# Shared-expert tiles 12 to 15 kept in SBUF, modulation sums moved earlier, gathers reordered on GpSimd

**Profile.** How to read it: one execution, slowest core, us unless ns; L and a number is a source line. 1 busy time by engine, 2 the same in 40 slices (tenths; PEclk the granted TensorE clock), 3 DMA queues, 4 the chain that set the end, 5 groups by cost and what they waited for, 6 DMA issues and landing times.

```text
span 839.5 us, 14623 instructions; the slowest of 8 cores (825.0 to 839.5 us)
## 1 busy us (share of the span) xinstructions
PE 613.8 (73%) x4067; PEld 284.1 (34%) x4067; DVE 383.5 (46%) x590; ACT 321.6 (38%) x424; POOL 342.2 (41%) x404
## 2 busy tenths in 40 slices
PE   0332667388588788887787597819888799999983
PEld 0332232132232222232243253405434354444441
DVE  4244446368433667776287842203322333333332
ACT  0403234276476757776323222203222233333330
POOL 2000426205600123445005572203777766666654
PEclk9999859579779978787699799959999999999998
DMA  9996098946980197989878999963989978787876
GB/s 218 250 337 220 6 180 225 170 126 146 270 149 1 41 240 185 258 204 225 219 218 194 178 218 241 225 170 75 160 133 147 146 119 131 124 127 128 128 112 87
DMA packets 72617, 141.25 MB, mean 168 GB/s; under 512 B 9408, under 2 KB 36512, under 8 KB 72544
## 3 DMA queue, kind: packets, MB, share of 16 engines
q0 software_dynamic: 47040, 62.43, 51.7%
q1 hardware_dynamic: 24192, 77.61, 27.9%
q10 hardware_dynamic: 1312, 0.28, 0.2%
HBM read 130.57 MB, written 41.42 MB: 205 GB/s over the span
## 4 chain that ended last, share of the span: by engine, by line
DMA 31%; PE 29%; issue 15%; DVE 13%; ACT 6%; POOL 4%; ACTq 1%; DVEq 0%; POOLq 0%; SPq 0%
DMA y<-yb,idx_s 12%; DMA xg<-h_rows,idx_g 9%; PE sp L930 4%; DMA wq_in<-wq 4%; PE ps L951 4%; PE ps L887 3%; PE sp L1032 3%; DVE acc L1175 3%; DMA q_aug<-bbf 2%; ACT pT L1607 2%; POOL y L758 2%; DMA xg<-h_rows 2%; PE sp L1035 1%; PE ps L1025 1%; PE ps L1032 1%
## 5 line engine op out<-in xcount | busy, mean ns | idle before, releaser
L1607 ACT ACTIVATE pT<-sp 128x1024 bf16<-128x1024 f32 (+3 forms) x160 | 140.0, 896 | 106.2 <-PE sp L930 53.5
L758 POOL DMA_INDIRECT y<-yb,idx_s x78 | 123.3, 1580 | 78.0 <-DVE yb L1463 48.6
L1035 PE MATMUL sp<-w,xT 128*128 x624 | 149.9, 384 | 2.6 <-ACT xT L1634 1.5
L1445 DVE TENSOR_TENSOR act_s<-sp,silu_s 128x512 bf16<-128x512 f32 x55 | 38.0, 691 | 170.3 <-PE sp L1035 132.6
L1634 ACT COPY xT<-ps 128x1024 bf16<-128x1024 bf16 x55 | 55.7, 1012 | 127.4 <-PE ps L1025 119.1
L930 PE MATMUL sp<-q_aug,k_aug 64*128 64x512 bf16 (+3 forms) x320 | 66.9, 413 | 36.2 <-DMA q_aug<-bbf 26.6
L1648 ACT ACTIVATE silu_s<-sp 128x512 bf16<-128x512 f32 x55 | 32.8, 597 | 149.3 <-PE sp L1035 60.9
L1035 PEld LDWEIGHTS sp<-w,xT 128*128 128x128 bf16 x624 | 59.9, 99 | 70.6 <-issue 17.4
L1463 DVE SCALAR_TENSOR_TENSOR yb<-ps,w_slot,gbv 128x512 f32<-128x512 f32 x78 | 58.6, 751 | 52.7 <-PE ps L1035 38.8
L1035 PE MATMUL ps<-w,actT 128*128 x312 | 74.9, 384 | 1.1 <-ACT actT L1640 1.1
L951 PE MATMUL ps<-pT,va 128*32 128x512 bf16 (+3 forms) x320 | 66.2, 412 | 0.0
(11 more groups left out here) (204 smaller groups left out, 880.3 us busy)
## 6 DMA issues: line engine op xcount, KB each, us to landing
wm<-wmod SPq DMA_DIRECT2D x48, 512.0 KB, 10.0
xr<-x SPq DMA_DIRECT2D x16, 512.0 KB, 16.6
w<-w_up POOLq DMA_DIRECT2D x64, 128.0 KB
w<-w_down POOLq DMA_DIRECT2D x64, 128.0 KB
xw<-x SPq DMA_DIRECT2D x16, 512.0 KB, 7.9
y<-xw SPq DMA_DIRECT2D x16, 512.0 KB, 7.5
w<-w_gate POOLq DMA_DIRECT2D x64, 128.0 KB
yb<-y SPq DMA_DIRECT2D x10, 512.0 KB, 6.8
```

The costliest lines, as they stand in the source:

```text
L758: gpsimd.indirect_dma_start(dy_half[:, :], bass.IndirectOffsetOnAxis(ap=idx_s[:, dch, r:r + 1], axis=0), yb[:, t % 2, cols], None, compute ...
L1035: m = pe.matmul(dst, lhsT, w_k[k][:].rearrange("p a b -> p (a b)")[:, bass.ds(place, 512)], start=start, stop=stop)
L1607: act.activation(pT[:, u % 4, :, 0:w], sp[u % 2][:, :, 0:w], ACT.Exp).then_inc(a_exp, 1)
```

**Starting point.**

| what | value |
|---|---|
| median of 3 runs | 842.96 us (839.74 to 855.52) |
| profiled execution: its own time / its span | 841.08 us / 839.5 us |
| busy: PE, DVE, ACT, POOL | 613.8, 383.5, 321.6, 342.2 us |
| DMA moved | 141.25 MB, mean 168 GB/s |
| x1 tile stored (y<-xw) or loaded | 512.0 KB each, 7.5 us to landing for the store |
| weight pages (w<-w_gate, w_up, w_down) | 64 each, 128.0 KB each as written to SBUF |
| modulation sums, DVE acc L1175 | 42 of 1327 ns, 55.7 us |

**Reference program.**

```python
mod = (_silu(L0_c) @ L0_wmod).reshape(8, 6, 1, -1)
sa, ca, ga, sb, cb, gb = (mod[:, 0], mod[:, 1], mod[:, 2], mod[:, 3], mod[:, 4], mod[:, 5])
ga = (2 * (ga >= 0) - 1) * jnp.maximum(jnp.abs(ga), 0.25)      # gb likewise
h = _layernorm(x) * (1 + ca) + sa
x = x + ga * attention(h)          # causal, 8 heads, 2 kv groups, latent of 32
h = _layernorm(x) * (1 + cb) + sb
shared = silu(h @ W_shared_gate) * (h @ W_shared_up) @ W_shared_down       # 1024 -> 512 -> 1024
probs = softmax(h @ W_g); the top 2 of 8 experts of each row, weighted by probs
x = x + gb * (shared + sum over the chosen experts of silu(h @ W_gate[e]) * (h @ W_up[e]) @ W_down[e] * score)
```

**Patch.** The shared expert goes through the tiles in the order 0, 1, 12, 2, 13, 3, 14, 4, 15, 5 to 11. Tiles 12 to 15 ("kept") don't store x1, load it back or load h2 back: the down projection adds straight into the x1 buffer `xw`, and the gate and up matmuls take the router's transposed h2 `xTr` (four buffers in place of two, the new two in page 17). The shared gate and up weights, and the transposition of the loaded tiles, are rearranged to the router's order of columns. The post pieces of tiles 12 to 15 are spread over the first eight shared tiles, the router's steps go from t = 4..8 to t = 8..13, and the loads of experts 3 to 6 behind them: pages 22 and 5 at t = 8, pages 20, 21, 4 and 17 at t = 10 (page 17 had been loaded under the attention), the other eleven from t = 12. The shared pages 0 to 5 are loaded in the attention of chunk 2 in place of chunk 3. The modulation sums 3 and 5 are each done one chunk earlier. In the routed stage a gather is issued three slots ahead, behind the transposition and before the adds of the slot before, in place of two slots ahead at the head of a slot.

```diff
-SLOT = {t: t % 4 if t < 12 else t % 2 for t in range(NT)}
+ORDER = (0, 1, 12, 2, 13, 3, 14, 4, 15, 5, 6, 7, 8, 9, 10, 11)
+KEPT = tuple(t for t in range(NT) if ORDER[t] >= 12)
+LOADED = tuple(t for t in range(NT) if t not in KEPT)
+XT_NO = {t: sum(b <= t for b in LOADED) for t in range(NT)}
+XT_NO.update({t: len(LOADED) + t - NT + 1 for t in range(NT, NT + NR)})
+SLOT = {t: n % 4 if n < 8 else n % 2 for n, t in enumerate(LOADED)}
...
 def routed_tile(t):
-    s = []
-    if t + 2 < NT + NR:
-        s.append(("gat", t + 2))
-    s += [("g", t), ("at", t - 1), ("u2", t)]
+    s = [("g", t), ("at", t - 1), ("u2", t)]
     if t + 1 < NT + NR:
         s.append(("xt", t + 1))
+    if t + 3 < NT + NR:
+        s.append(("gat", t + 3))
     s.append(("dn", t - 1))
...
-    f = weave(prep_turn(1) + prep_project(1), sums[2] + rows[2] + fold)
-    f = with_weights(weave(f, prep_rows(2)), [("lwo", h) for h in range(8)] + loads((15, 16, 17), UPP) + loads((16, 17), LOW))
+    f = weave(prep_turn(1) + prep_project(1), sums[2] + rows[2] + fold + sums[3] + rows[3])
+    f = with_weights(weave(f, prep_rows(2)), [("lwo", h) for h in range(8)] + loads((15, 16), UPP) + loads((16, 17), LOW))
     s += merge(attention(0), f)
-    f = weave(prep_turn(2) + prep_project(2), sums[3] + rows[3] + sums[4] + rows[4])
+    f = weave(prep_turn(2) + prep_project(2), sums[4] + rows[4] + sums[5] + rows[5])
...
-    f = weave(prep_turn(3) + prep_project(3), sums[5] + rows[5])
-    f = with_weights(f, loads((12, 13, 14, 15), LOW) + loads((20, 21), LOW))
-    f += [("ldx", 0), ("ldx", 1)] + with_weights(post_run(range(0, 3)), loads((22, 23), LOW) + loads((6, 14), UPP))
+    f = prep_turn(3) + prep_project(3)
+    f = with_weights(f, loads((12, 13, 14, 15), LOW) + loads((20, 21), LOW) + loads((0, 1, 2), LOW))
+    f += [("ldx", 0), ("ldx", 1)] + with_weights(post_run(range(0, 3)), loads((22, 23), LOW) + loads((6, 14), UPP) + loads((3, 4, 5), LOW))
     s += merge(attention(2), f)
-    f = with_weights(post_run(range(3, 12)), loads(range(8), LOW) + loads((0,), UPP))
+    f = with_weights(post_run(range(3, 12)), loads((6, 7), LOW) + loads((0,), UPP))
...
-    rest = {n: [] for n in range(-1, NT)}
-    for n, i in enumerate(range(12, 16)):
-        for k in range(5):
-            rest[n - 1 + (k + 1) // 2 if k else n - 1] += post(i)[k]
+    tail = post_run(range(12, 16))
+    done = {n: tail.index(("rt", n)) + 1 for n in range(12, 16)}
+    rest = {-1: tail[:6], 0: tail[6:9], 1: tail[9:done[12]], 2: tail[done[12]:done[12] + 3], 3: tail[done[12] + 3:done[13]],
+            5: tail[done[13]:done[14]], 7: tail[done[14]:]}
     s += rest[-1]
     s.append(("xt", 0))
-    early = loads((20, 21, 22, 4, 5), UPP)
+    early = loads((22, 5), UPP)
+    kept = loads((20, 21, 4, 17), UPP)
     late = loads((7, 9, 10, 11, 18, 19, 8, 23, 1, 2, 3), UPP)
     for t in range(NT):
         s += shared_tile(t)
-        s += rest[t]
-        if t == 4:
+        s += rest.get(t, [])
+        if t == 8:
             s += [("s_a", 0), ("s_b", 0)] + early
-        if t == 5:
+        if t == 9:
             s += [("s_c", 0), ("s_d", 0)]
-        if t == 7:
+        if t == 12:
             s.append(("s_e", 0))
-        if t == 8:
+        if t == 13:
             s.append(("s_f", 0))
-        if t >= 8:
-            s += late[:7]
-            del late[:7]
-    s += [("gat", NT), ("gat", NT + 1), ("xt", NT)]
+        if t == 10:
+            s += kept
+        if t >= 12:
+            s += late[:9]
+            del late[:9]
+    s += late + [("gat", NT), ("gat", NT + 1), ("xt", NT), ("gat", NT + 2)]
...
-        xTr = [high("xTr%d" % k, [128, NDC, 128], BF16, 4, 2048 * k) for k in range(2)]
+        xTr = [high("xTr%d" % k, [128, NDC, 128], BF16, (4, 17)[k // 2], 2048 * (k % 2)) for k in range(4)]
...
                 def store_x1(i):
+                    if i >= 12:
+                        return
...
                 def store_y(t):
-                    k = SLOT[t]
+                    n = ORDER[t]
                     sync.wait_ge(v_y, 2 * (t + 1))
+                    if t in KEPT:
+                        sync.dma_start(out=dy[128 * n:128 * (n + 1), :], in_=xw[n % NX][:]).then_inc(d_x1[n % NX], 16)
...
-                    gpsimd.wait_ge(p_xt, t - 1)
+                    gpsimd.wait_ge(p_xt, XT_NO[max(t - 2, NT - 1)])
...
                 def x_transpose(t):
...
-                        m = pe.transpose(psb[4][:, 128 * dc:128 * (dc + 1)], rows[:, 128 * dc:128 * (dc + 1)], identb[:])
+                        cols = rows.rearrange("p (a k) -> p k a", k=8)[:, dc, :] if t < NT else rows[:, 128 * dc:128 * (dc + 1)]
+                        m = pe.transpose(psb[4][:, 128 * dc:128 * (dc + 1)], cols, identb[:])
...
+                def x_operand(t):
+                    return xTr[ORDER[t] % 4] if t in KEPT else xT[t % 2]
...
-                        m = expert_mm(t, ps[0][:, :], xT[t % 2][:, dc, :], dc, dc == 0, dc == NDC - 1)
+                        m = expert_mm(t, ps[0][:, :], x_operand(t)[:, dc, :], dc, dc == 0, dc == NDC - 1)
...
-                            row = y_rows[SLOT[t]][:, cols]
+                            row = xw[ORDER[t] % NX][:, cols] if t in KEPT else y_rows[SLOT[t]][:, cols]
```

More of the change, by code:

```diff
@@ L152, in merge @@
     return s
-SLOT = {t: t % 4 if t < 12 else t % 2 for t in range(NT)}
-EARLIER = {t: [b for b in range(t) if SLOT[b] == SLOT[t]] for t in range(NT)}
-USES = [sum(SLOT[t] == k for t in range(NT)) for k in range(4)]
+ORDER = (0, 1, 12, 2, 13, 3, 14, 4, 15, 5, 6, 7, 8, 9, 10, 11)
[4 more added lines that the diff above has]
+SLOT = {t: n % 4 if n < 8 else n % 2 for n, t in enumerate(LOADED)}
+EARLIER = {t: [b for b in LOADED if b < t and SLOT[b] == SLOT[t]] for t in LOADED}
+USES = [sum(SLOT[t] == k for t in LOADED) for k in range(4)]
 def shared_tile(t):
@@ L165, in shared_tile @@
     s.append(("u2", t))
-    if t + 1 < NT:
+    if t + 1 < NT and t + 1 in LOADED:
         s.append(("xt", t + 1))
@@ L169, in shared_tile @@
         s.append(("dn", t - 1))
[L170 to L175, removed]
+    if t in LOADED:
+        n = LOADED.index(t)
+        if n + 3 < len(LOADED):
+            s.append(("lh", LOADED[n + 3]))
+        if 0 < n < 8:
+            s.append(("ly", LOADED[n + 2]))
+        elif n in (9, 10):
+            s.append(("ly", LOADED[n + 1]))
     return s
 def routed_tile(t):
-    s = []
-    if t + 2 < NT + NR:
-        s.append(("gat", t + 2))
-    s += [("g", t), ("at", t - 1), ("u2", t)]
+    s = [("g", t), ("at", t - 1), ("u2", t)]
     if t + 1 < NT + NR:
         s.append(("xt", t + 1))
+    if t + 3 < NT + NR:
+        s.append(("gat", t + 3))
     s.append(("dn", t - 1))
@@ L231, in schedule @@
     s += [("pv", NU - 2), ("pv", NU - 1), ("nz", 3, 3), ("tail", 0)]
-    s += [("lh", 0), ("lh", 1), ("lh", 2), ("ly", 0), ("ly", 1), ("ly", 2)]
-    rest = {n: [] for n in range(-1, NT)}
-    for n, i in enumerate(range(12, 16)):
-        for k in range(5):
-            rest[n - 1 + (k + 1) // 2 if k else n - 1] += post(i)[k]
+    s += [("lh", t) for t in LOADED[:3]] + [("ly", t) for t in LOADED[:3]]
+    tail = post_run(range(12, 16))
+    done = {n: tail.index(("rt", n)) + 1 for n in range(12, 16)}
+    rest = {-1: tail[:6], 0: tail[6:9], 1: tail[9:done[12]], 2: tail[done[12]:done[12] + 3], 3: tail[done[12] + 3:done[13]],
+            5: tail[done[13]:done[14]], 7: tail[done[14]:]}
     s += rest[-1]
     s.append(("xt", 0))
-    early = loads((20, 21, 22, 4, 5), UPP)
+    early = loads((22, 5), UPP)
+    kept = loads((20, 21, 4, 17), UPP)
     late = loads((7, 9, 10, 11, 18, 19, 8, 23, 1, 2, 3), UPP)
@@ L572, in load_h2 @@
                     if EARLIER[t]:
-                        sync.wait_ge(p_xt, EARLIER[t][-1] + 1)
+                        sync.wait_ge(p_xt, XT_NO[EARLIER[t][-1]])
                     elif k < 2:
@@ L577, in load_h2 @@
                         sync.wait_ge(p_s, NU)
-                    sync.wait_ge(d_h2w[t % 2], 16 * (t // 2 + 1))
-                    sync.dma_start(out=h_rows[k], in_=d_h2[128 * t:128 * (t + 1), :]).then_inc(d_hg[k], 16)
+                    n = ORDER[t]
+                    sync.wait_ge(d_h2w[n % 2], 16 * (n // 2 + 1))
+                    sync.dma_start(out=h_rows[k], in_=d_h2[128 * n:128 * (n + 1), :]).then_inc(d_hg[k], 16)
                 def load_y(t):
@@ L588, in load_y @@
                         sync.wait_ge(p_pv, NU)
-                    sync.wait_ge(d_x1[t % NX], 16 * (t // NX + 1))
-                    sync.dma_start(out=y_rows[k], in_=dy[128 * t:128 * (t + 1), :]).then_inc(d_yl[k], 16)
+                    n = ORDER[t]
+                    sync.wait_ge(d_x1[n % NX], 16 * (n // NX + 1))
+                    sync.dma_start(out=y_rows[k], in_=dy[128 * n:128 * (n + 1), :]).then_inc(d_yl[k], 16)
                 def store_y(t):
-                    k = SLOT[t]
+                    n = ORDER[t]
                     sync.wait_ge(v_y, 2 * (t + 1))
```

(49 more changed lines are left out.)

**Estimate beforehand.** The prediction took the DMA engines as the limit behind the attention, up to the first routed gather. From 843 us it took 5 (traffic), 6 (gathers) and 1 (sums), giving 831 us, between 813 and 847.

**Outcome.** The edit cost 3.4% of the run time.

The changed kernel takes 870.01 us (median of 4 runs, 867.49 to 871.23) against 849.24 us for the kernel before in the same series (4 runs). The ratio is 1.034, with a 95% interval of 1.031 to 1.038: slower by about 29 us.

What follows compares the result with a forecast made beforehand.

Steps and rivals of the forecast that it cites:

- Five of 21 us are gained from the DMA traffic that is saved: Behind the attention, before the first routed gather: 5 MB less traffic, about 21 us at 242 GB/s, of which 5 us gained.
- Page 17 costs over 2 us: Behind the attention: page 17 is now loaded there too, 4 x 128 KB as written, over 2 us against the saving.
- The loads start some 15 us later, and the map later too: Shared stage: first weight loads start at the ninth tile, not the fifth, some 15 us later; the router's map comes later too.
- The worst case is 850 us, with the gather 15 us later: Before the routed stage: 68 loads don't fit, first gather 15 us later, 850 us; chance of over 2% slower 0.06.
- The moved modulation sums give 1 us: Attention: 10 us of DVE work moves from chunks 2 and 1 to earlier ones, 1 us gained.
- The earlier gathers give 6 us: Routed stage: gathers issued ahead of two scatter-adds come some 3 us earlier; 6 us gained of PE's 22.2 us wait.

**Why the prediction was wrong.**

The forecast was 831 us, between 813 and 847; measured were 870 us, slower by 3.4%. The main cause is in the shared stage: the weight loads of experts 3 to 6 start later, and the first gather of the routed stage is queued behind them. PE waited 47 us for it in place of 17 us (median of 8 cores), and the stretch from the first shared to the first routed matmul took 183.4 us in place of 152.5 us. Leaving out 44 of these loads let the routed stage begin 44.5 us earlier (one run), which shows that the wait is for them. In what follows, the map is the router's table of which row goes to which slot, behind which GpSimd issues most of the loads, and a page is a place in SBUF for weights.

**"Five of 21 us are gained from the DMA traffic that is saved."** This step failed, and turned the sign. The saving was priced at the rate of a full stretch (5 MB at 242 GB/s), but the four kept tiles are the 3rd, 5th, 7th and 9th of sixteen. Their results are stored at 440 to 497 us, and from 415 to 500 us the changed kernel's DMA engines are busy for only 0.44 to 0.46 of the time. A transfer left out there buys next to nothing, and the full stretch now has the loads and stores of other tiles in it. Two runs bear it out: with the router's steps early, the kernel that keeps the tiles needed 175.0 us from the first shared to the first routed matmul, and the kernel before with just the same 16 page loads late and no tile kept needed 171.4 us.

**"Page 17 costs over 2 us."** Only four added loads were priced. But keeping the tiles also holds pages 20, 21 and 4 until the kept tiles are done with them, so 60 loads in place of 44 come behind the router's work, at 1.0 us or more each (44.5 us for 44). Moving these 16 loads alone cost 18 to 19 us of the stretch, and 18 us of the time (ratio 1.021). No single part that a run shows is larger, and the diff had it in full view.

**"The loads start some 15 us later, and the map later too."** The mechanism was named, its size missed. The first loads went out at 474 us in place of 448 us, and the map was done at 530.3 us in place of 484.7. With the router's steps and all the loads behind them put late in the kernel before, the stretch took 19 us more and the kernel 16 us more (858.7 us). Put back early in the changed kernel, they gave 8.4 us of the stretch and 9 us of the time (861.1 us). The two delays don't add (19 and 19 us alone, 31 us together): both open the same hole in front of the same full stretch, and 12 of the 16 page loads were late in the run with the router late, too.

**"The worst case is 850 us, with the gather 15 us later."** This rival, loads that can't be fitted in before the routed stage, was the right one, with a chance of only 0.06 given to a loss of over 2%. The first routed matmul came 40 us later, 9 of them from the attention and 31 from the loads.

**"The moved modulation sums give 1 us."** They cost 9 to 11 us. They were counted as idle DVE time moved from one chunk to another, and what stands behind them in the order was not looked at. The scores of the attention's chunk 1 hang on projections that run under chunk 0 and whose copies DVE makes between the sums, and on PE a matmul that needs all eight sums stands ahead of more projections; PE waited 12.4 us at this and the matmul like it for the eight sums before. The step before the scores of chunk 1 (the exponential of its bound) came at 169.1 us in place of 158.3, and chunk 2, which lost its sums, ran hardly faster (55.5 us from this step to the next chunk's before, 54.8 us after). With the sums moved alone this step came at 171.3 us and the kernel took 858.3 us against 847.0 us (ratio 1.010, 1.002 to 1.019).

**"The earlier gathers give 6 us."** Right in kind, and too small: 10 us. With the order of the gathers changed alone the kernel took 832.8 us, ratio 0.988 (0.984 to 0.993). PE's waits for gathers in the routed stage fell only from 22.2 to 16.7 us in the profiles (slowest core of each), while DVE's for the adds rose from 9.5 to 71.5 us. So the sum of PE's own waits doesn't give the whole gain. Why it is twice the fall in this wait is not shown; a gather issued between two tiles' adds, and no longer after them, also shifts when GpSimd and the queue are free, and that wasn't measured apart.

Together: 31 (loads) + 9 (sums, at the start of the shared stage) - 11 (routed stage) is 29 us, as the ratio of 1.034 has it. How the 31 us are shared out depends on what is moved first: the late pages took 19 us with no tile kept (23 with four), which leaves 8 to 12 us to the late router; the late router with 12 of the 16 page loads took 19 us, which leaves 12.

The Trainium skill, DMA: Bandwidth & Descriptors, section "SWDGE vs HWDGE vs iDMA", says that of the queues that GpSimd's software fills only one is allocated. The traces fit it: the gather issued at 571.5 us landed 25.1 us later behind the loads, and with 44 loads left out PE waited at most 5.6 us for it on any core. The section "Issuing engines are not separate DMA queues" says that DMAs of all issuing engines run on the same 16 engines and interleave. The trace agrees: loads of 256 KB of h2 that SyncE issues landed in 3.3 to 4.1 us from 428 to 517 us in the changed kernel, and in 11.5 and 12.4 us at 521 and 527 us, when GpSimd's weight loads filled the DMA engines.

**What to carry to other kernels.**

Price a saved transfer by the stretch it leaves, not by the stretch that is full: if DMA has room there, it is worth little, and the buffer that it keeps alive may push other transfers into the full one. When a buffer lives longer, list what is loaded into its place and where those loads then stand against the last free point. When work of an engine with slack is moved, look at what stands behind it in its own order and in that of the engine that consumes it; and time the parts of a mixed change apart, as here one line of the schedule was worth 1.2% by itself.

**What was not expected of the hardware.**

A load of 128 KB as written (256 KB read, converted on the way) costs at least 1.0 us of a full stretch: without 44 of them the next stage began 44.5 us earlier. GpSimd itself can be stopped: in the changed kernel it issued 33 loads in 19.5 us from 518.87 us on, then stood for 18.48 us (9.9 to 22.6 us over the cores) with nothing to wait for that the profile shows, while the DMA share was 1.09, and went on at 556.88 us. An issue of four loads otherwise takes 2.1 to 2.4 us.

On every core of every kernel that has so many, this pause comes behind the 41st weight load that GpSimd issues in the shared stage, whichever load that is. On core 0 it lasted 19.95 us with the pages alone late and 11.19 us with the router early, where it is the 17th of the 44 late loads as in the changed kernel. With the router late it is the 21st of them and took 6.66 us, and the kernel before has a pause of 0.22 us at the same place, the first 20 loads having gone out 40 us and more earlier:

```profile
530.32 1.59 POOL L717 DMA_DIRECT2D w<-w_down  x3 [6.66 <-issue]
```

```profile
501.23 1.59 POOL L714 DMA_DIRECT2D w<-w_down  x3 [0.22 <-issue]
```

So the place goes by a count and the length by the backlog; what it is that runs full is left open. Whether the pause costs time is not shown either, since a gather issued sooner would still land behind the same loads.
